# A column of scores moved behind the values, a root by a power on GpSimd, and a copy of x one tile earlier

### What is the reference?

```python
x = x + lru(layernorm(x))                       # x: 4 x 1024 x 128; linear recurrence over 64 complex states
z = layernorm(x)
h = z + attention(rmsnorm(z, ln1_w))            # 16 heads of 8, softmax over 1024 keys
h = h + moe(rmsnorm(h, ln2_w))                  # 8 experts, 2 per token, 128 -> 256 -> 128, silu(w1 x) * (w3 x)
x = x + h
# rmsnorm(v, w) = v * rsqrt(mean(v * v) + 1e-5) * w
```

### Which lines change?

There are three parts. In attention the last column of a group, and the small items that follow the group, are issued at the start of the next group, which is behind the value products; the four value products raise their semaphore once, by four, and not one by one. In the front GpSimd computes the root's start itself with a power of -0.5 and makes two Newton rounds instead of three; VectorE's two seed operations go. Among the experts ScalarE copies the turned x of the next four tiles in tile 2 of 4, where it is turned, instead of tile 3.

```diff
-            SUM_STEPS, NORM_STEPS, PICK_STEPS, PLACE_STEPS = 10, 12, 13, 14
+            SUM_STEPS, NORM_STEPS, PICK_STEPS, PLACE_STEPS = 12, 8, 13, 14
...
-                gp.tensor_scalar(var, rstd, 1.0 / H, EPS, ALU.mult, ALU.add).then_inc(f_mean, 1)
+                step(gp.tensor_scalar(var, rstd, 1.0 / H, EPS, ALU.mult, ALU.add))
+                step(gp.tensor_tensor(rstd, var, power[:, :], ALU.pow))
...
-                gp.wait_ge(f_seed, t + 1)
-                for _ in range(3):
+                for _ in range(2):
...
-                if j % 4 == 3 and j + 1 < TILES_T:
+                if j % 4 == 2 and j + 2 < TILES_T:
                     save_x(j // 4 + 1)
...
-                    maxima(16, 20, following)
-                    if t is not None:
-                        seed(t, own + 5)
-                    maxima(20, PAIRS - 2, following)
-                    finish_o(quad, 1, following + (O_LATE + 1), row_banks(O_LATE), own + (5 + extra))
+                    maxima(16, PAIRS - 2, following)
+                    finish_o(quad, 1, following + (O_LATE + 1), row_banks(O_LATE), own + 5)
...
-                if j in LATE_SEED:
-                    seed(LATE_SEED[j], start)
-                    start += 1
...
-                    pe.matmul(ps[32 * head:32 * head + VW, PV_BANK, :], vpad[:, slot, kt, head, :],
-                              prob[:, v % RING, :],
-                              start=(kt == 0), stop=(kt == TILES - 1), skip_group_check=True).then_inc(pv_done, 1)
+                    ins = pe.matmul(ps[32 * head:32 * head + VW, PV_BANK, :], vpad[:, slot, kt, head, :],
+                                    prob[:, v % RING, :],
+                                    start=(kt == 0), stop=(kt == TILES - 1), skip_group_check=True)
+                ins.then_inc(pv_done, HQ)
...
+            def last_of(g, job, slot, base, kind, t=None):
+
+                score_cols(4 * g + 3, 4 * g + 4, slot, base, kind)
+                for name in EXTRA[kind].get(g, ()):
+                    if name in ("m_own", "m_next"):
+                        turn_maxima(job + ("m_own", "m_next").index(name) + 1, base, item_pos(name, kind), kind)
+                    else:
+                        col_item(name, t, base, kind)
...
+                if g > 0:
+                    last_of(g - 1, job, slot, base, kind, t)
+                elif not opening:
+                    last_of(15, job - 2, 1 - slot, *before)
...
-                score_cols(4 * g, 4 * g + 1, slot, base, kind)
                 rows(0)
-                score_cols(4 * g + 1, 4 * g + 3, slot, base, kind)
+                score_cols(4 * g, 4 * g + 2, slot, base, kind)
                 rows(1)
-                score_cols(4 * g + 3, 4 * g + 4, slot, base, kind)
+                score_cols(4 * g + 2, 4 * g + 3, slot, base, kind)
...
-                for name in EXTRA[kind].get(g, ()):
-                    if name in ("m_own", "m_next"):
-                        turn_maxima(job + ("m_own", "m_next").index(name) + 1, base, item_pos(name, kind), kind)
-                    else:
-                        col_item(name, t, base, kind)
...
                 if after is None:
+                    last_of(15, 4 * i + 2, 1, base[1], kinds[1])
                     weigh_values(15, 1, base[1], kinds[1])
```

More of the change, by code:

```diff
@@ L150, in build_program @@
         weigh = sb("weigh", [P, 2, 4])
+        power = sb("power", [P, 4])
         tanh = sb("tanh", [P, 4])
@@ L199, in build_program @@
         att_st, h_read = sem("att_st"), sem("h_read")
-        f_mean, f_seed, f_norm, f_gap, f_hot, f_tanh = (
-            sem(n) for n in ("f_mean", "f_seed", "f_norm", "f_gap", "f_hot", "f_tanh"))
+        f_norm, f_gap, f_hot, f_tanh = (
+            sem(n) for n in ("f_norm", "f_gap", "f_hot", "f_tanh"))
         scattered, f_tab = sem("scattered"), sem("f_tab")
@@ L295, in build_program @@
         LATE_POS = {item: n for n, item in enumerate(LATE.values())}
-        LATE_SEED = {12: 6, 31: 7}
         COMBINE = 60
@@ L430, in _ @@
             gp.memset(ones[:, :], 1.0).then_inc(consts, 1)
+            gp.memset(power[:, :], -0.5).then_inc(consts, 1)
             gp.iota(iota_t[:, :], pattern=[[1, TILES_A]], base=0, channel_multiplier=0,
@@ L436, in _ @@
                     allow_small_or_imprecise_dtypes=True).then_inc(consts, 1)
-            gp.wait_ge(consts, 5)
+            gp.wait_ge(consts, 6)
             gp.affine_select(out=ident[:, :], in_=ident[:, :], compare_op=ALU.not_equal, fill=1.0,
@@ L450, in clear_maxima @@
                     gp.memset(qpack[r:r + PARTS, slot, :, :, :].bitcast(F32), 0.0).then_inc(q_clear, 1)
-            gp.wait_ge(consts, 9)
+            gp.wait_ge(consts, 10)
             for par in range(2):
@@ L1126, in finish_o @@
                     o[:, :, 0:HD], rden[:, :].unsqueeze(2).to_broadcast([P, 4 * HQ, HD]), ALU.mult).then_inc(row_free, 1)
[L1129 to L1137, removed]
             PER_QUAD = 6
@@ L1143, in _, with dve_quad @@
             start += 2
-            def dve_quad(i, slot, own, last=False, t=None):
+            def dve_quad(i, slot, own, last=False):
                 base = i * (2 * ROW_ITEMS) + slot * ROW_ITEMS
@@ L1148, in dve_quad @@
                 following = base + ROW_ITEMS
-                extra = 0 if t is None else 1
                 maxima(PAIRS - 2, PAIRS, base)
@@ L1165, in dve_quad @@
                     finish_o(quad, 1, O_LAST + 2, FINAL_BANK, own + 3)
-            with loop(dve, 0, 2) as i:
+            with loop(dve, 0, QUADS // 2 - 1) as i:
                 own = i * (2 * PER_QUAD) + start
@@ L1170, in _ @@
                 dve_quad(i, 1, own + PER_QUAD)
[L1171 to L1179, removed]
+            start += (QUADS - 2) * PER_QUAD
+            dve_quad(QUADS // 2 - 1, 0, start)
+            start += PER_QUAD
             dve_quad(QUADS // 2 - 1, 1, start, last=True)
@@ L1231, in _ @@
             pe.sem_inc(h_read, 1)
-            pe.wait_ge(consts, 9)
+            pe.wait_ge(consts, 10)
             pe.wait_ge(w_in, 16 * 15)
```

### Where does the old version spend its time?

The page is one execution under the profiler, slowest core; times in us unless marked ns, Lnnn a source line. Parts: engine busy times, 40 slices in busy tenths (PEclk is TensorE's granted clock), DMA queues, the critical chain, the costliest instruction groups (busy, mean ns, idle before and its releaser), DMA issues. The chain is left out here.

```text
span 1226.5 us, 21943 instructions
## 1 busy us (share of the span) xinstructions
PE 1005.6 (82%) x5592; PEld 472.9 (39%) x5592; DVE 836.4 (68%) x1286; ACT 666.3 (54%) x1382; POOL 417.4 (34%) x767
## 2 busy tenths in 40 slices
PE   0156666999999999999999999999999968777850
PEld 0034442333333344334344344434443235554530
DVE  5667658788888778888888888888884013232552
ACT  1001111577777677777777777777776534333320
POOL 6103310010110143433433523524522434644676
PEclk9988776899999989999999999999998579988985
DMA  8954566010100100100101101101100012212342
GB/s 267 383 193 137 137 175 169 2 36 10 36 26 10 37 28 10 44 26 18 43 12 33 43 10 35 43 10 35 44 1 2 17 37 64 72 50 70 95 131 71
DMA packets 61944, 81.56 MB, mean 67 GB/s; under 512 B 8512, under 2 KB 39488, under 8 KB 61504
## 3 DMA queue, kind: packets, MB, share of 16 engines
q1 hardware_dynamic: 45808, 51.93, 15.0%
q10 hardware_dynamic: 11984, 20.59, 4.6%
q0 software_dynamic: 4096, 8.40, 2.4%
HBM read 32.12 MB, written 48.23 MB: 66 GB/s over the span
## 5 line engine op out<-in xcount | busy, mean ns | idle before, releaser
L1084 DVE TENSOR_REDUCE smax<-ps 128x2 f32<-128x1024 f32 x512 | 601.9, 1221 | 96.5 <-PE ps L1273 93.4
L853 ACT ACTIVATE prob<-ps 128x512 f32<-128x512 f32 x1024 | 528.8, 603 | 160.2 <-PE ps L1322 157.5
L1322 PE MATMUL ps<-qpack,kpack 34*128 34x512 f32 x1024 | 383.7, 458 | 23.6 <-ACT prob L853 11.5
L1273 PE MATMUL ps<-kpack,qpack 34*128 34x512 f32 x1024 | 314.2, 452 | 10.0 <-DVE smax L1084 9.1
L1322 PEld LDWEIGHTS ps<-qpack,kpack 34*128 34x128 f32 x1024 | 172.9, 189 | 297.2 <-ACT prob L853 250.2
L1332 PE MATMUL ps<-prob,vpad 128*32 128x512 f32 x2048 | 284.7, 629 | 0.0
L1273 PEld LDWEIGHTS ps<-kpack,qpack 34*128 34x128 f32 x1024 | 138.2, 189 | 41.3 <-DVE smax L1084 28.5
L450 POOL MEMSET qpack<- 2x2048 f32 x32 | 57.6, 1799 | 207.9 <-PE ps L1322 205.2
L1190 DVE TENSOR_TENSOR prob<-ps,prob 128x256 f32<-128x256 f32 x80 | 34.0, 424 | 104.9 <-ACT prob L906 103.6
L1498 PE MATMUL ps<-w,ws 128*128 x160 | 89.2, 642 | 15.3 <-ACT ws L899 15.3
L906 ACT ACTIVATE prob<-ps 128x256 f32<-128x256 f32 x80 | 30.8, 385 | 86.6 <-PE ps L1498 86.6
(11 more groups left out here) (211 smaller groups left out, 880.7 us busy)
## 6 DMA issues: line engine op xcount, KB each, us to landing
by_expert_rows<-prob ACTq DMA_DIRECT2D x4, 4864.0 KB, 30.9
q_parts<-qk SPq DMA_DIRECT2D x32, 256.0 KB, 3.9
k_parts<-qk SPq DMA_DIRECT2D x32, 256.0 KB, 4.0
kpack<-k_parts SPq DMA_DIRECT2D x32, 256.0 KB, 3.9
qpack<-q_parts SPq DMA_DIRECT2D x64, 128.0 KB, 3.2
vall<-by_expert_rows SPq DMA_DIRECT2D x80, 64.0 KB, 1.9
by_expert_rows<-vall SPq DMA_DIRECT2D x80, 64.0 KB
w<-w_t SPq DMA_DIRECT2D x3, 1024.0 KB, 10.2
```

The source lines that it names most:

```text
L853: act.activation(prob[:, v % RING, :], bank(col_bank(pos, kind)), ACT.Exp).then_inc(col_free, 1)
L1084: dve.tensor_reduce(smax[:, half, :, pair, qt, kh], ps[:, first:first + 2, :], AX_X, ALU.max).then_inc(row_free, 1)
L1273: ins = pe.matmul(bank(first + par), qpack[r:r + ROWS, slot, half, pair, qt * P:(qt + 1) * P], kpack[r:r + ROWS, slot, pair, kh * HALF:(kh ...
L1322: pe.matmul(bank(col_bank(pos, kind)), kpack[r:r + ROWS, slot, head // 2, kt * P:(kt + 1) * P], qpack[r:r + ROWS, slot, half, head // 2, : ...
```

### How fast was the old version?

| | before |
|---|---|
| median of three runs, us | 1237.22 |
| profiled execution, us (its span) | 1228.28 (1226.5) |
| TensorE busy | 1005.6 us, 82% |
| VectorE busy | 836.4 us, 68% |
| ScalarE busy | 666.3 us, 54% |
| GpSimd busy | 417.4 us, 34% |
| mean granted TensorE clock | 0.915 of full speed |

### What was expected?

It counted attention (to about 985 us), the expert tiles and GpSimd's last gathers; 9 us gained less 2 in attention gave 7 from the profiled 1228, 11 from the median with the early copy counted fully: about 1226 us, range 1209 to 1242.

### Did it help?

The edit cost 1.1% of the run time.

The changed kernel took 1246.61 us (median of ten runs, lowest 1244.86), the kernel before 1234.89 us in ten runs; the ratio is 1.011, with a 95% interval of 1.0079 to 1.0142. Two executions of the changed kernel took 1333 and 1336 us at a mean granted clock of 0.80; the ratio leaves them out. It is 1.1% slower, where about 1% faster was forecast.

The account below looks back on a forecast made before the run.

Parts of the forecast that it names:

- Moving the last column behind the values only changes names: In attention: the last column becomes first of four; no gain, perhaps 2 us lost where other items share the three banks.
- the ring: TensorE's cycle in attention: first column after the values, its exponential, the bank this frees, last column before the values, values.
- The early copy of x removes 15.3 us of waits: Among the experts: copying x earlier removes 19 waits worth 15.3 us, 0.8 us for each four tiles.
- The power removes waits both ways: Norms: VectorE's 8.3 us wait for the mean and GpSimd's 6.83 us for the seed go; last norm about 7 us earlier.
- Before the last 24 tiles only GpSimd's chain counts: Among the experts: TensorE waits for rows GpSimd places, so only GpSimd's chain counts, 9 us; gathers then run unbroken from 1140.95 us.
- 9 less 2 is 7 from the profiled 1228, 11 from the median: Whole kernel: 9 us gained less 2 in attention; 11 from the median counts the early copy fully; about 1226 us.
- The way to the other side: Attention: exponential before the values no longer hides, 0.1 us in 256 groups, 1252 us; chance of over 1% slower 0.10.

### Why was the prediction wrong?

**The main cause: TensorE's granted clock stays at half for 96 us in attention instead of 14.** In both kernels it falls at 422 to 424 us, after ScalarE freed a bank late and TensorE stood idle (2.41 us before, 1.36 after). ScalarE had itself stood for 2.58 us (2.43 after); why, no run tells. Before, the clock was back at 438 us; after, at 518 us. In those 96 us the changed kernel ran 362 matmul instructions and the kernel before 544; at 5.97 per us the difference is 30.5 of the 32.9 us that attention lost. With the pause filled by three more matmuls the clock did not fall there, and 570 ran; that kernel still took 1237.7 us, because the clock fell at 858 us instead, for 79 us.

**It is the attention order that brings the loss, and in it the place of two items.** With attention put back as it was and the two other parts kept, the kernel took 1219.8 us instead of 1246.6. Among the small items that the change moved behind the last column are the two long ones of a block, the turned (transposed) attention and the projection. The granted clock from 420 to 940 us, in one traced execution of each kernel (for the second row the fastest of four, for the last the longest of four), parts by their place:

| kernel | these two items | clock, 420 to 940 us | median, us |
|---|---|---|---|
| before | straight behind the values | 0.99 | 1234.9 |
| the two other parts, attention as before | straight behind the values | 0.99 | 1219.8 |
| changed, all items put back | straight behind the values | 0.98 | 1221.3 |
| changed, only these two put back | straight behind the values | 0.98 | 1218.4 |
| changed | behind the last column | 0.91 | 1246.6 |
| changed, only the other items put back | behind the last column | 0.92 | 1234.8 |
| changed, the pause filled | behind the last column | 0.92 | 1237.7 |
| before, with the new order alone | behind the last column | 0.84 | 1300.5 |

**How their place acts on the clock is not shown.** It looks plain at first. TensorE's timeline before, where the clock rose (in the window 437 to 438 us):

```profile
434.69 1.93 PE L1332 MATMUL ps<-prob,vpad 128*32 128x512 f32 x8
436.55 1.60 PE L1351 MATMUL ps<-wo,qk 128*128 128x128 f32 x8
438.09 0.49 PE L1322 MATMUL ps<-qpack,kpack 34*128 34x512 f32 x1
```

The projection (line 1351, shown as eight matmuls) follows straight on the values (line 1332); the next column already runs at full clock. After, at the same place:

```profile
434.05 1.93 PE L1310 MATMUL ps<-prob,vpad 128*32 128x512 f32 x8
435.91 0.79 PE L1300 MATMUL ps<-qpack,kpack 34*128 34x512 f32 x1
436.63 2.07 PE L1330 MATMUL ps<-wo,qk 128*128 128x128 f32 x8
438.64 0.79 PE L1251 MATMUL ps<-kpack,qpack 34*128 34x512 f32 x2
```

The moved column (line 1300) stands alone between the values and the projection for 0.72 us, and the clock stays. It rose only at 518 us, at a turned output (the transposed sum of the weighted values), which every kernel here issues straight behind the values:

```profile
515.19 1.94 PE L1310 MATMUL ps<-prob,vpad 128*32 128x512 f32 x8
517.06 1.08 PE L1364 MATMUL ps<-ident,oT 128*128 128x128 f32 x4
518.07 0.50 PE L1300 MATMUL ps<-qpack,kpack 34*128 34x512 f32 x1
```

In every trace each rise between 420 and 940 us came at a batch of four or eight matmuls straight behind the values, or within 2 us of its end. But only three of these twelve rises came at an item that the change moves; nine came at a turned output, which it does not move. Nor does each such batch raise the clock: in the changed kernel two turned outputs, at 442.50 and 477.58 us, passed before the one at 517.06 did it. With only the two long items put back:

```profile
434.18 1.93 PE L1318 MATMUL ps<-prob,vpad 128*32 128x512 f32 x8
436.04 2.08 PE L1338 MATMUL ps<-wo,qk 128*128 128x128 f32 x8
438.05 0.79 PE L1308 MATMUL ps<-qpack,kpack 34*128 34x512 f32 x1
...
442.21 1.12 PE L1372 MATMUL ps<-ident,oT 128*128 128x128 f32 x4
443.25 0.60 PE L1308 MATMUL ps<-qpack,kpack 34*128 34x512 f32 x1
```

The projection at 436.04 us did not raise it, the turned output at 442.21 us did (the column behind it takes 0.60 us instead of 0.79). And with only the other items put back, TensorE issued the same batches in the same order from the fall to the first turned output as the changed kernel does, the lone column before the projection included; there the turned output, at 444.54 us, raised the clock, and the low stretch lasted 21 us. So the column in between does not by itself keep the clock low for 96 us. That each such batch is a chance, and that the change took the longest ones away, would fit the table but is not shown. Why one raises the clock and the next does not stays open, as does why the order alone, without the power and the early copy, held it low for 171 us.

The Trainium skill's page TensorE: Matmul & The Clock Gate tells, under "A second HAM failure mode: psum-queue depth-cycling", of a kernel that idles briefly between groups of matmuls as it goes round its PSUM banks, and whose clock goes to and fro between the two levels. The trace agrees that only 0.50 and 1.00 occur over longer stretches and that a pause for a bank came before the fall; it differs in that the clock did not go to and fro but stayed at 0.50 for some 95 us with TensorE shown busy throughout.

Point by point:

- *Moving the last column behind the values only changes names; no gain there, perhaps 2 us lost.* Right at full clock: ScalarE's wait for the first column is 0.64 us (before 0.63), two quads with a front last 93.84 us (93.83). This is nonetheless the step that failed: the column kept its place in the ring, but it took the place of the items, which had followed straight on the values, and the forecast counted all of attention at the clock of the kernel before, without a term for the clock. It priced the move at 2 us; attention lost 32.9, through 96 us at half clock.
- *The early copy of x removes 15.3 us of waits.* Right: 0.9 us is left. Against the 14.4 us saved, TensorE stood 12.9 us longer for GpSimd: for the last block's norm 11.2 us (before 2.5), which the forecast did not name, and for the rows of the last 24 tiles 9.7 us (before 5.5), which it did.
- *The power removes waits both ways; the last block's norm comes 7 us earlier.* Nearly right: from VectorE's first product among the experts to the start of that norm's scaling it was 69.9 us instead of 78.3 (1097.66 - 1027.73 and 1077.49 - 999.24), 8.3 earlier. The power cost 1.05 us, which the forecast had not priced. And the wait of 6.83 us for the seed, which it counted, belonged to the block before the last; the last block's own was 0.49 us, so the gain reached it through that block's work on GpSimd.
- *Before the last 24 tiles only GpSimd's chain counts, and after its first gather it works without a pause; the sum there is 9 us.* Right in mechanism, low in size: the first gather came 11.8 us earlier after the first product, and the gathers to the end took 85.4 us (85.5). With attention as before and these two parts alone the kernel took 1219.8 us, 1.2% less than before (interval 0.1% to 2.3%). Its profiled execution took 16.3 us less than that of the kernel before, at the same mean clock (spans 1210.2 and 1226.5, clocks 0.916 and 0.915).
- *9 less 2 is 7 from the profiled 1228, 11 from the median: about 1226.* The 7 gives 1221 from the profiled time and 1230 from the median of 1237.2; the 11 does not come out of the terms named. This did not decide the outcome, which lies 20.6 us above 1226.
- The way to the other side (an exponential no longer hidden, 0.1 us in each of 256 groups: 1252 us) did not happen: the waits in the ring are as before, to 0.01 us. That 1252 lies near the measured 1246.6 is luck; the time went that way by another cause.

### What carries over to other kernels?

Before moving work on TensorE, look at the granted clock by windows, there and after each pause: a forecast that adds up waits at full clock has no term for a stretch at half clock, and here that stretch was the outcome. A small move in a loop can lengthen such a stretch or break it up without changing any wait in the loop, so try several places for the moved work, each with its times and its clock. Where one change carries a loss and a gain, as here (32.9 us lost in attention, 15.2 gained behind it), take its parts one by one. A busy share of 100% hid a loss of a third of the work.

### What did the runs show of the hardware?

- Half clock can last: 94.00 of 94 us shown busy at a granted clock of 0.50 (423 to 517 us in the changed kernel), and 171 us with the order alone, while the same loop ran for 442 us at 1.00 (518 to 960 us) once the clock was up.
- The same batches in the same order can raise the clock in one kernel and not in another: a turned output did at 444.54 us with the short items put back, and did not at 442.50 us in the changed kernel.
- The clock also falls without a pause of the matmuls that the trace shows: at 858 us, behind a lone column and four short matmuls, with the earlier pause filled; and four times some 3 us behind the logits' short matmuls, where these stood straight behind the values (at 472 us with all items put back; at 480, 675 and 870 us with the short ones).
- On GpSimd a power of 128 x 4 elements took 1.05 us, a multiplication of the same size 0.20 us.
